# Expert outputs scattered by addition onto two sums in DRAM, joined by one accumulating DMA

## What was changed

The scatters now carry `compute_op=ALU.add`. Even tiles add onto `out`, odd tiles onto a second DRAM tensor `other`. `out` is filled with `x1`, one store per batch by SyncE in the attention stage; `other` is zeroed there by one DMA. The destination of a token's three products is the same row (`dest_i` has step 0 over k). From the third tile on, GpSimd waits until the scatter two tiles earlier, the last on the same sum, has landed. After the last two have landed, one accumulating DMA adds `other` onto `out`. The loads of the products, the additions and the stores of the output are gone, and so is GpSimd's copy of `x1`.

```diff
-    results = nc.dram_tensor("results", (ROUTED + (E + IDLE) * P, D), F32, kind="Internal").ap()
+    other = nc.dram_tensor("other", (TOKENS + (E + IDLE) * P, D), F32, kind="Internal").ap()
+    sums = [out, other]
...
         @block.sync
...
+                if is_step(i, 4):
+                    sp.wait_ge(zeros_ready, 1)
+                    sp.dma_start(other[0:TOKENS, :].rearrange("(b n) d -> n b d", b=B),
+                                 zeros[:, None, :].to_broadcast([P, B, D])).then_inc(other_zeroed, 16)
+                if live(i - 1):
+                    sp.wait_ge(x1_done, i)
+                    sp.dma_start(out[(i - 1) * N:i * N, :], x1_now[1 - p][:, :]).then_inc(x1_out[1 - p], 16)
...
-            load_products(sp, 0)
-            for g in range(NF):
-                sp.wait_ge(sum_ready, g + 1)
-                sp.dma_start(out_v[:, fin(g), :], x1[:, fin(g), :]).then_inc(out_done, 16)
-            sp.wait_ge(out_done, 16 * NF)
...
         @block.gpsimd
...
-            nc.gpsimd.iota(dest_i[:, :, :], [[N * TOP_K, B], [1, TOP_K]], base=0, channel_multiplier=TOP_K)...
+            nc.gpsimd.iota(dest_i[:, :, :], [[N, B], [0, TOP_K]], base=0, channel_multiplier=1)...
...
-            def keep_x1(b):
-                pool.wait_ge(x1_done, b + 1)
-                nc.gpsimd.tensor_copy(x1[:, b:b + 1, :], x1_now[b % 2][:, None, :]).then_inc(x1_kept, 1)
...
+            pool.wait_ge(other_zeroed, 16)
+            for p in two:
+                pool.wait_ge(x1_out[p], 16 * B // 2)
             for s in range(TILES):
                 j = s % UNROLL
                 pool.wait_ge(yg_ready, s + 1)
-                pool.indirect_dma_start(results, bass.IndirectOffsetOnAxis(ap=xt[j][:, DEST:DEST + 1].bitcast(I32), axis=0),
-                                        yg[j][:, :], None).then_inc(y_out[j], 16)
+                if s >= 2:
+                    pool.wait_ge(y_out[(s - 2) % UNROLL], 16 * ((s - 2) // UNROLL + 1))
+                pool.indirect_dma_start(sums[s % 2], bass.IndirectOffsetOnAxis(ap=xt[j][:, DEST:DEST + 1].bitcast(I32), axis=0),
+                                        yg[j][:, :], None, compute_op=ALU.add).then_inc(y_out[j], 16)
+            for s in range(TILES - 2, TILES):
+                pool.wait_ge(y_out[s % UNROLL], 16 * (s // UNROLL + 1))
+            pool.dma_start(out[0:TOKENS, :].rearrange("(p b) d -> p (b d)", b=B),
+                           other[0:TOKENS, :].rearrange("(p b) d -> p (b d)", b=B), max_dma_last_dim=8192, accum_op=ALU.add).then_inc(out_done, 16)
+            pool.wait_ge(out_done, 16)
...
         @block.vector
...
                     if live(b - 2):
-                        dve.wait_ge(x1_kept, b - 1)
+                        dve.wait_ge(x1_out[q], 16 * (b // 2))
...
-            for g in range(NF):
-                dve.wait_ge(y_in[g], 16)
-                for k in range(TOP_K):
-                    add = nc.vector.tensor_tensor(x1[:, fin(g), :], x1[:, fin(g), :], prod_sb[:, fin(g), k, :], ALU.add)
-                    ...
```

More of the change, by code:

```diff
@@ L34, in xattn_moe @@
     NG = len(STARTS) - 1
-    FIN = 2
-    NF = B // FIN
     SCALE = DH ** -0.5
@@ L43, in xattn_moe @@
     ROUTED = B * N * TOP_K
+    TOKENS = B * N
     LAG1, LAG2 = 1, 4
@@ L62, in xattn_moe @@
     ROWS = 3
+    assert out.shape[0] == TOKENS + (E + IDLE) * P
     assert TILES <= P and H == 2 * P and E == B
@@ L81, in xattn_moe @@
         xbo = sb("xbo", [P, B, D])
-        x1 = sb("x1", [P, B, D])
+        zeros = sb("zeros", [P, D])
         wq_sb = sb("wq_sb", [P, HID])
@@ L162, in xattn_moe @@
         yg = [sb(f"yg{j}", [P, D]) for j in bufs]
-        prod_sb = sb("prod_sb", [P, B, TOP_K, D])
         x1_now = [sb(f"x1_now{p}", [P, D]) for p in two]
@@ L243, in xattn_moe @@
         x1_done = sem("x1_done")
-        x1_kept = sem("x1_kept")
+        x1_out = [sem(f"x1_out{p}") for p in range(2)]
+        zeros_ready = sem("zeros_ready")
+        other_zeroed = sem("other_zeroed")
         bn2_done = sem("bn2_done")
@@ L294, in xattn_moe @@
         y_out = [sem(f"y_out{j}") for j in range(UNROLL)]
-        y_in = [sem(f"y_in{g}") for g in range(NF)]
-        sum_step = sem("sum_step")
-        sum_ready = sem("sum_ready")
         out_done = sem("out_done")
         x_v = x.rearrange("b n d -> n b d")
-        out_v = out.rearrange("b n d -> n b d")
         def grp(g):
@@ L357, in load_c @@
             eng.dma_start(c_sb[p][:, :], ctx_in[bass.ds(b, 1), :, :].rearrange("a n d -> (a n) d")).then_inc(c_in[p], 16)
[L359 to L369, removed]
         block = ctx.enter_context(nc.Block())
@@ L452, in _ @@
                                         bo_sb[:, None, :].to_broadcast([P, STARTS[g + 1] - STARTS[g], D]), ALU.add).then_inc(xbo_ready, 1)
-            nc.gpsimd.iota(dest_i[:, :, :], [[N * TOP_K, B], [1, TOP_K]], base=0, channel_multiplier=TOP_K).then_inc(cast_ready, 1)
-            nc.gpsimd.iota(fill_dest[:, :], [[P, E + IDLE]], base=ROUTED, channel_multiplier=1).then_inc(cast_ready, 1)
+            nc.gpsimd.memset(zeros[:, :], 0.0).then_inc(zeros_ready, 1)
+            nc.gpsimd.iota(dest_i[:, :, :], [[N, B], [0, TOP_K]], base=0, channel_multiplier=1).then_inc(cast_ready, 1)
+            nc.gpsimd.iota(fill_dest[:, :], [[P, E + IDLE]], base=TOKENS, channel_multiplier=1).then_inc(cast_ready, 1)
             nc.gpsimd.iota(tile_i[:, :], [[1, 1]], base=0, channel_multiplier=1).then_inc(cast_ready, 1)
@@ L500, in step @@
                     rstd_of(i - 1)
-                    keep_x1(i - 1)
                 if live(i - 3) and i < B:
@@ L615, in _ @@
             tiles(tile_step, LAG2, act)
-            load_products(act, 1)
         @block.vector
@@ L848, in _ @@
             tiles(tile_step, LAG2, dve, 1, E - 1)
-            dve.wait_ge(x1_kept, B)
-            for g in range(NF):
-                dve.wait_ge(y_in[g], 16)
-                for k in range(TOP_K):
-                    add = nc.vector.tensor_tensor(x1[:, fin(g), :], x1[:, fin(g), :], prod_sb[:, fin(g), k, :], ALU.add)
[L855 to L858, removed]
         @block.tensor
@@ L1038 @@
         args.append(nc.dram_tensor(f"in_{name}", a.shape, mybir.dt.from_np(a.dtype), kind="ExternalInput").ap())
-    out = nc.dram_tensor("out", arrays["in_x"].shape, F32, kind="ExternalOutput").ap()
+    b, n, d = arrays["in_x"].shape
+    out = nc.dram_tensor("out", (b * n + 32 * 128, d), F32, kind="ExternalOutput").ap()
     xattn_moe(nc, *args, out)
     r = run_bass_kernel_spmd(nc, [arrays], core_ids=[0])
-    return r.results[0]["out"]
+    return r.results[0]["out"][0:b * n, :].reshape(b, n, d)
```

## The computation

```python
def reference(x, ctx_1024, Wq, Wk, Wv, Wo, bo, gate, W1, b1, W2, b2):
    # x, ctx_1024: (16, 128, 128) float32; 8 heads of 64
    x = x + xattn(layernorm(x), ctx_1024, Wq, Wk, Wv, Wo, bo)      # x1
    x = x + ffn(layernorm(x), gate, W1, b1, W2, b2)
    return x

def ffn(x, gate, W1, b1, W2, b2):
    raw_gate = softmax(einsum('btd,de->bte', x, gate))
    _, topk_idx = top_k(raw_gate, 3)
    mask = one_hot(topk_idx, 16).sum(axis=2)
    gate_topk = mask * raw_gate / sum(mask * raw_gate)
    hidden = relu(einsum('btd,edh->bteh', x, W1) + b1)             # h = 256
    expert_out = einsum('bteh,ehd->bted', hidden, W2) + b2
    return einsum('bte,bted->btd', gate_topk, expert_out)
```

## Baseline

| | |
|---|---|
| time, median of 3 | 270.25 us (269.76 to 270.75) |
| profiled execution: its time, its span | 269.96 us, 268.2 us |
| busy over the span | PE 79%, DVE 66%, ACT 60%, POOL 56% |
| granted TensorE clock, mean | 0.902 of full speed |
| first scatter of a tile, last scatter of a tile | 167.0 us, 249.5 us |

### Its profile

The page is one execution under the profiler, slowest core; times in us unless marked ns, Lnnn a source line. Parts: engine busy times, 40 slices in busy tenths (PEclk is TensorE's granted clock), DMA queues, the critical chain, the costliest instruction groups (busy, mean ns, idle before and its releaser), DMA issues.

```text
span 268.2 us, 6204 instructions
## 1 busy us (share of the span) xinstructions
PE 213.1 (79%) x1750; PEld 180.9 (67%) x1751; DVE 177.5 (66%) x671; ACT 161.0 (60%) x610; POOL 149.6 (56%) x194
## 2 busy tenths in 40 slices
PE   1948999999999999999773209989998998997000
PEld 1737788888988888888662107979987996995000
DVE  1684778988888888988875603555554554654076
ACT  2363889888888889888721104766675675664000
POOL 2399110465656665565678720776776776777200
PEclk9997999999999999999955557999999999999655
DMA  6611499122222231410111335333333333311395
GB/s 214 190 37 53 143 345 257 52 73 74 80 81 79 63 86 61 122 32 21 32 40 50 129 112 122 103 106 92 100 101 99 108 109 89 98 49 49 90 399 167
DMA packets 32010, 28.86 MB, mean 108 GB/s; under 512 B 4208, under 2 KB 29424, under 8 KB 31600
## 3 DMA queue, kind: packets, MB, share of 16 engines
q1 hardware_dynamic: 24816, 17.12, 23.1%
q0 software_dynamic: 3728, 8.46, 8.6%
q10 hardware_dynamic: 3440, 2.97, 3.5%
HBM read 17.97 MB, written 10.57 MB: 106 GB/s over the span
## 4 chain that ended last, share of the span: by engine, by line
PE 68%; DVE 10%; POOL 6%; DMA 6%; issue 5%; ACT 2%; SPq 1%; POOLq 0%; DVEq 0%; ACTq 0%
PE s_ps L1006 11%; PE s_ps L921 6%; PE q_ps L1013 5%; PE q_ps L871 5%; PE k_ps L1013 5%; PE oT_ps L932 5%; PE o_ps L959 5%; PE k_ps L871 4%; PE v_ps L886 4%; POOL lists L473 4%; DVE x L854 4%; PE k_ps L893 3%; PE v_ps L1018 3%; PE oT_ps L1018 2%; PE q_ps L893 2%
## 5 line engine op out<-in xcount | busy, mean ns | idle before, releaser
L518 POOL DMA_INDIRECT results<-yg,xt x64 | 61.3, 957 | 33.3 <-issue 17.1
L473 POOL DMA_INDIRECT lists<-xrow,slot x48 | 55.1, 1149 | 39.1 <-DVE xrow L669 25.4
L545 ACT ACTIVATE prob<-s_ps,nmax 128x128 f32<-128x128 f32 x128 | 45.3, 371 | 14.2 <-DVE nmax L645 14.2
L610 ACT ACTIVATE yg<-y_sb,xt 128x128 f32<-128x128 f32 x64 | 25.7, 402 | 27.5 <-DVE y_sb L840 27.5
L1006 PE MATMUL s_ps<-w_sb,hidT 128*128 x256 | 39.6, 277 | 1.5 <-ACT hidT L613 1.5
L840 DVE TENSOR_TENSOR y_sb<-s_ps,b_sb 128x128 f32<-128x128 f32 x64 | 18.7, 292 | 29.7 <-PE s_ps L1006 29.7
L1006 PEld LDWEIGHTS s_ps<-w_sb,hidT 128*128 128x128 f32 x256 | 33.6, 192 | 2.4 <-issue 2.4
L641 DVE TENSOR_REDUCE smax<-s_ps 128x4 f32<-128x512 f32 x32 | 22.2, 694 | 9.7 <-PE s_ps L921 9.7
L545 ACT ACTIVATION_READ_ACCUMULATOR prob<-s_ps,nmax 128x1 f32 x128 | 26.8, 209 | 0.0
L793 DVE TENSOR_TENSOR prob<-prob,rsum 128x512 f32<-128x512 f32 x32 | 23.6, 736 | 1.1
L845 DVE TENSOR_TENSOR hid<-q_ps,b_sb 128x256 f32<-128x256 f32 x32 | 13.6, 425 | 12.9 <-PE q_ps L1013 8.9
(11 more groups left out here) (137 smaller groups left out, 487.2 us busy)
## 6 DMA issues: line engine op xcount, KB each, us to landing
xt<-lists SPq DMA_DIRECT2D x64, 65.0 KB, 1.9
w_sb<-in_L_ffn_W SPq DMA_DIRECT2D x32, 128.0 KB, 2.7
b_sb<-in_L_ffn_b SPq DMA_DIRECT2D x1, 2048.0 KB, 8.0
prod_sb<-results SPq DMA_DIRECT2D x4, 384.0 KB, 6.3
prod_sb<-results ACTq DMA_DIRECT2D x4, 384.0 KB, 7.1
lists<-filling ACTq DMA_DIRECT2D x1, 1040.0 KB, 11.0
b_sb<-in_L_ffn_b SPq DMA_DIRECT2D x1, 1024.0 KB, 10.7
results<-yg,xt POOLq DMA_INDIRECT x64, 2.2
```

The costliest lines, as they stand in the source:

```text
L473: pool.indirect_dma_start(lists, bass.IndirectOffsetOnAxis(ap=slot[q][:, k:k + 1], axis=0), xrow[b % ROWS][:, k, :], None).then_inc(listed ...
L518: pool.indirect_dma_start(results, bass.IndirectOffsetOnAxis(ap=xt[j][:, DEST:DEST + 1].bitcast(I32), axis=0), yg[j][:, :], None).then_inc ...
L545: last = nc.scalar.activation(prob[p][:, g, c, :], s_ps[g][:, c, :], ACT.Exp, bias=nmax[p][:, g, c:c + 1], scale=SCALE, accum_out=psum_row ...
L610: nc.scalar.activation(yg[k][:, :], y_sb[k % 2][:, :], ACT.Copy, scale=xt[k][:, GATE:GATE + 1]).then_inc(yg_ready, 1)
```

## Measured

Run time went up by 18.8%.

The changed kernel takes 320.9 us (median of 4 runs, 319.14 to 323.29) against 270.11 us before: ratio 1.188, interval 1.184 to 1.193. It is slower by about 51 us. The profiled execution took 319.7 us with a span of 317.9 us, 49.7 us more than the 268.2 us before.

The account below looks back on a forecast made before the run. The prediction took GpSimd's own cycle of about 1.26 us to nearly set the scatter stage, with the landing two tiles back setting the new pace. 270.25 + 5 (pace) - 8 (tail) = 267 us, range 260 to 284.

Parts of the forecast that it names:

- The pace: The 64 scatters: from 1.31 us to 1.40 us a tile, 0.09 us more, about 5 us in all.
- GpSimd's own cycle: Scatter stage: GpSimd's work per scatter, 0.96 us of it the scatter, about 1.26 us, nearly sets the stage.
- The landing: Adding scatters: landing estimated at 2.7 us, against 2.2 us today, as the rows of the sum are read too.
- The reaction: Scatter stage: 0.1 us from the landing two tiles back to the start of the next scatter.
- the prediction's own formula: Scatter stage: landing plus reaction for two tiles, divided by two; 2.8 / 2 = 1.40 us a tile.
- strongest way to the other side: Scatters: landing of 3.3 us or more gives 1.7 us a tile, 287 us; slower by over 0.3% had chance 0.41.
- 1.15 us a tile: Scatter stage: at today's landing of 2.2 us plus 0.1 us, two tiles pass in 2.3 us, which would be hidden.
- The tail: After the last scatter's landing: 7.8 us in place of 16.4 us; gain 8.6 us at best, likelier about 8.
- the sum: Tail: one issue about 1.3 us, 1 MB read from each sum 5.2 us, about 1.3 us to landing; 7.8 us.
- the further allowance for a slower rate when adding: Tail: 9 to 12 us allowed in the range instead of 7.8 us, should the joining DMA run slower.
- The attention stage: 16 stores and one zeroing added, SyncE and DMA queues far from full, GpSimd loses a short copy: nothing counted.

## Looking back

### Why the prediction was wrong

**The main cause.** The kernel became 51 us slower because the 64 scatters, issued one after the other by GpSimd, went from 1.31 to 2.08 us a tile; their stage took 131.3 us instead of 82.5 us. Two costs make it, and each was measured alone. With only the adding turned on in the kernel before, and no scatter waiting for another, the stage took 117.6 us (308.05 us in all), 35 us more: an adding scatter keeps GpSimd for 1.56 us instead of 0.96 us, and 0.30 us follow. With only the waits, and plain scatters, it took 98.0 us (288.75 us in all), 15.5 us more. The two sum to 50.6 us, and both at once measured 48.7 us. The adding is the larger part; the wait for the scatter two tiles back adds 0.22 us a tile to it (2.08 less 1.86).

**The pace, where the prediction failed.** The prediction said rightly that GpSimd's own cycle of about 1.26 us nearly sets the stage. It then let that cycle stand and asked only about the landing. That is the step that failed: it never put a price on GpSimd's own work for an adding scatter. Since that engine was already the limit, with 0.05 us a tile between its cycle and the pace, nearly all of what is added goes to the time 63 times: 0.60 less 0.05 us, by 63, is 35 us, which is what the stage grew by with the adding alone.

**The landing.** It was estimated at 2.7 us and measured 3.3 us. The Trainium skill, in "DMA: Bandwidth & Descriptors", section "Rules for kernel authors", says that an accumulating DMA reads its destination and writes it later. No trace shows that reading by itself; they show what an adding scatter costs, 3.3 us to landing against 2.2 us, in 144 packets instead of 32. Of the 1.1 us, 0.6 us is GpSimd's longer work, since the landing is counted from the issue and the packets start only after that work.

**The reaction.** The prediction allowed 0.1 us from the landing to the next scatter and gave no source for it; 0.08 us is what SyncE took from a landing to its next load at the end of the kernel before (251.76 to 251.84 us). GpSimd takes 0.75 us. With a landing of 3.3 us the prediction's own formula, the wait for two tiles divided by two, gives (3.3 + 0.1) / 2 = 1.70 us; with the measured reaction (3.3 + 0.75) / 2 = 2.03 us, close to the 2.08 us measured. Its strongest way to the other side had a landing of 3.3 us, named as a condition without a reason for it, and said 287 us; it lacked this reaction, and even so its 287 us lay outside the stated range of 260 to 284 us. For the same reason the waits weren't hidden behind plain scatters either, as the prediction had it at 1.15 us a tile: two tiles took 2.99 us.

Some 0.5 us of the 0.75 us seems to go with a second wait ahead of the DMA and not with the landing. In the kernel before, whose scatters wait for `yg` alone, the first scatter started 0.27 us after its `yg` was complete (166.74 to 167.01 us). With only the adding turned on, the first scatter has one more wait ahead of it, long fulfilled, and started 0.77 us after its `yg` (168.25 to 169.02 us). That is one start in each kernel, and no run tried it alone.

**The tail.** The prediction put 7.8 us, 9 to 12 us in its range, from the landing of the last scatter to the end. It measured 13.1 us: 1.13 us until the join was issued, 7.7 us to its landing, 4.3 us of empty end. The first two are 8.8 us against the 7.8 us of the sum. The rest of the miss is the empty end, which the sum had no term for. It is nearly all DRAIN, an instruction at the end of GpSimd's own program, 3.8 us during which no engine is busy; in the kernel before it ends 8.4 us ahead of the end of the span, behind other work. The tail did get shorter, as forecast, but by 3.3 us (16.4 to 13.1 us) where 8 us were counted. The transfer itself was priced about right, by counting 1 MB read from each sum: 7.7 us from issue to landing. A plain copy of the same shape, which reads one of them, landed after 5.3 us. So the further allowance for a slower rate when adding wasn't needed. What was missing is the 1.13 us ahead of the issue, where the sum had 0.3 us, and the empty end.

**The attention stage.** The prediction counted nothing there. The last scatter to the lists was issued 2.9 us later (157.87 us against 154.95 us) and the first result scatter 3.3 us later. Not the bytes did it but the order on SyncE: its wait for `x1` at the end of a step put the context load of the next one 7 to 8 us later, into a crowd of other loads, where it took 8.8 us. With each store of `x1` issued one SyncE step later and the rest of the program unchanged, the last scatter to the lists was issued at 154.25 us instead of 157.87 us, and the kernel took 318.4 us instead of 320.9 us.

**What stays open.** Why GpSimd needs 1.56 us for an adding scatter is only described here: its rows travel one to a packet, 144 packets instead of 32, and the time rose with them; that the one follows from the other wasn't tried. The empty end is GpSimd's DRAIN, but what sets its length is open: 3.8 us with the joining DMA as adding or as plain copy, 5.5 us without it, 5.95 us with plain scatters, and 10.9 us where GpSimd didn't wait for the join. Also open is what delayed the late landings, up to 3.1 us, in the kernel with plain scatters and waits.

### What to carry to other kernels

Before a DMA is turned into an adding one, price it on the engine that issues it, not only in the queue: when GpSimd's own cycle is already the pace of a stage, work saved behind the stage (here 3.3 us of tail) can't pay for 0.60 us more on every tile. A wait for an earlier DMA is hidden only if landing plus the engine's reaction fits into the time until its turn, and the reaction has to be read for that engine. Look also at what GpSimd's program does after its last DMA: a DRAIN that was hidden behind other engines' work is added to the time once GpSimd is the last to finish. A store with a wait, put into the queue that also prefetches, delays every load behind it; give it its place where its data are long ready.

### What the runs showed of the hardware

- An indirect scatter of 128 rows of 512 B took GpSimd 0.96 us plain and 1.56 us adding, and landed 2.2 and 3.3 us after its issue. The plain one's rows went in 16 packets of 4096 B, the adding one's in 128 of 512 B. The Trainium skill's "DMA: Bandwidth & Descriptors", section "Anatomy of one DMA — SWDGE (gpsimd) path", calls the generation of descriptors small and variable beside a fixed part of about 2 us. The traces agree for the whole of a plain scatter (2.2 us), but for a row of scatters from one engine the generation, 0.96 or 1.56 us, is what sets the pace.
- From the landing of its own scatter to the start of the next, GpSimd took 0.75 us, both adding and plain. After the `yg` of a first scatter it took 0.27 us with that wait alone and 0.77 us with a second wait ahead of the DMA. SyncE issued a load 0.08 us after the last landing in the kernel before.
- An adding DMA of 1 MB from DRAM to DRAM landed after 7.7 us, a plain one of the same shape after 5.3 us.
- GpSimd's program ends in a DRAIN. Begun after its last DMA had landed it took 3.8 to 5.95 us; begun at the issue of the join, 10.9 us, and it ended 3.0 us after the landing. In the kernel before it ended at 259.8 us of 268.2 us, hidden; in the kernels that end with GpSimd's DMAs it left 3.2 to 6.4 us at the end with no engine busy.
